# Attention: straight-line loops, x loaded two tiles in advance, the three-way softmax's reciprocal moved by one or two heads

### What does this kernel compute?

```python
def attention(x, Wq, Wk, Wv, Wo, rel_W, rel_b, logical_bias, gate_W, ...):  # x: (8, 1024, 256), 16 heads of 16
    q, k, v = (x @ W.T + b for each, reshaped to (b, s, 16, 16))
    attn_scores = jnp.einsum('bihd,bjhd->bhij', q, k) / scale
    li = x @ rel_W[:, :d].T
    lj = x @ rel_W[:, d:].T
    logits = li[:, :, None, :] + lj[:, None, :, :] + rel_b        # (b, s, s, 3)
    relation_probs = jax.nn.softmax(logits, axis=-1)              # the three-way softmax
    bias = jnp.einsum('bijk,hk->bhij', relation_probs, logical_bias)
    gate = jax.nn.sigmoid(x @ gate_W.T + gate_b)                  # (b, s, 16)
    attn_weights = jax.nn.softmax(attn_scores + gate * bias, axis=-1)
    out = jnp.einsum('bhij,bjhd->bihd', attn_weights, v).reshape(b, s, d)
    return out @ Wo.T + bo

x = x + attention(layernorm(x), ...)
x = x + fp8_linear(layernorm(x), ...)
x = x + mamba_block(layernorm(x), ...)
x = x + gated_mlp(x, ...)
```

### What does the change do?

The two inner loops over pairs of tiles become Python loops, so that their code is written out; the outer loop over pairs of batches stays a hardware loop. The x tile is loaded one tile earlier (one more load ahead of the loop, and a wait for the last loads at the end). In the relation softmax `act_y0` moves from head 8 to head 6 and `dve_y` from head 11 to head 10; on GpSimd the product of the Newton step, `pool_t`, moves between the two halves of `pool_f` for head 12.

```diff
--- before.py
+++ after.py
@@ -400,15 +400,22 @@
                 alone(pool, rel_y, t + 1, pool_own)
             nc.gpsimd.tensor_tensor(R[k][n][:], R[k][n][:], R2[:], ALU.mult).then_inc(p_ok, 1)
 
-        def pool_f(pool, t, k, h):
+        def pool_f_begin(pool, t, k, h):
             U = H * t + h
-            i = NPH * t + POOL_HEADS.index(h)
             r = rows_sb[h % NROW]
             alone(pool, p_ok, 2 * t + 2, pool_own)
             alone(pool, t_ok, 2 * U + 2, pool_own)
             nc.gpsimd.tensor_scalar(r[:], R[k][1][:], rho[:, h:h + 1], 0.0, ALU.mult, ALU.add).then_inc(fp_step, 1)
+
+        def pool_f_end(pool, t, k, h):
+            i = NPH * t + POOL_HEADS.index(h)
+            r = rows_sb[h % NROW]
             alone(pool, fp_step, i + 1, pool_own)
             nc.gpsimd.tensor_tensor(r[:], r[:], R[k][0][:], ALU.add).then_inc(fp_ok, 1)
+
+        def pool_f(pool, t, k, h):
+            pool_f_begin(pool, t, k, h)
+            pool_f_end(pool, t, k, h)
 
         def pool_gT(pool, p):
             alone(pool, eT_ok, p + 1, pool_own)
@@ -769,7 +776,7 @@
                 if start_i == 0:
                     for k in range(2):
                         body(eng, first + k, k, par, k, True, True, True, before=par if k else 1 - par)
-                with eng.Fori(1, NT // 2 - ends) as i:
+                for i in range(1, NT // 2 - ends):
                     for k in range(2):
                         body(eng, first + 2 * i + k, k, par, 2 * i + k, True, True, True, before=par)
                 for k in range(2 * ends):
@@ -786,7 +793,7 @@
                     pairs(b * NT, 0, par, b)
             for k in range(2):
                 body(eng, (B - 1) * NT + k, k, 1, k, False, True, True, before=1 if k else 0)
-            with eng.Fori(1, NT // 2 - 1) as i:
+            for i in range(1, NT // 2 - 1):
                 for k in range(2):
                     body(eng, (B - 1) * NT + 2 * i + k, k, 1, 2 * i + k, False, True, True, before=1)
             for k in range(2):
@@ -808,10 +815,11 @@
                 alone(sp, g_st, 128, sp_own)
                 sp_first_keys(sp, 1)
                 sp_parts(sp, NT)
+                sp_x(sp, NT + 1, 1)
 
             def body(sp, t, k, par, ib, pro, post, look, before, batch=None):
                 if pro:
-                    sp_x(sp, t + AHEAD, 1 - k)
+                    sp_x(sp, t + AHEAD + 1, k)
                 if look:
                     sp_q6(sp, t + 1, 1 - k)
                 if not isinstance(t, int) or t >= 2:
@@ -828,6 +836,7 @@
                 sp_xr(sp, TILES - 1)
                 sp_out(sp, TILES - 1)
                 sp.wait_ge(st, 16 * TILES)
+                sp.wait_ge(x_in_s, 16 * (TILES + 2))
 
             sp.sem_inc(parts_w, 16 * NT + 16)
             sp.sem_inc(x_in_s, 16 * NT)
@@ -869,11 +878,12 @@
                     pool_lo(pool, t - 1 + AHEAD)
                 if post:
                     pool_xrb(pool, t - 1)
-                pool_f(pool, t, k, 12)
+                pool_f_begin(pool, t, k, 12)
+                if look:
+                    pool_t(pool, t + 1)
+                pool_f_end(pool, t, k, 12)
                 if pro:
                     pool_ge(pool, t + NT)
-                if look:
-                    pool_t(pool, t + 1)
                 for n in range(2 * look):
                     pool_p(pool, t + 1, 1 - k, n)
                 if pro:
@@ -963,7 +973,7 @@
                         dve_v(dve, t + NT, 1 - par, ib)
                     if post and u == 7:
                         dve_norm(dve, t - 1)
-                    if look and u == 11:
+                    if look and u == 10:
                         dve_y(dve, t + 1)
                     if pro and u == 13:
                         dve_gate(dve, t + NT)
@@ -1093,7 +1103,7 @@
                         act_gate(act, t + NT, 1 - par, ib)
                     if pro and u == 8:
                         act_xT(act, t + AHEAD)
-                    if look and u == 8:
+                    if look and u == 6:
                         act_y0(act, t + 1)
                     if pro and u == 12:
                         act_d(act, t + AHEAD)
```

### Where does the old version spend its time?

One profiled execution on the slowest core, in us unless ns is written; L12 is line 12 of the kernel. 1 busy time (PEld: TensorE's weight loads), 2 busy tenths in 40 slices (PEclk: granted clock), 3 DMA queues, 4 the chain that ended last, 5 costly groups with the idle time before them and its releaser, 6 DMA issues. The chain is left out here.

```text
span 6218.6 us, 125297 instructions
## 1 busy us (share of the span) xinstructions
PE 5465.2 (88%) x40162; PEld 3538.9 (57%) x40162; DVE 4684.7 (75%) x6099; ACT 4429.8 (71%) x7069; POOL 3649.6 (59%) x2010
## 2 busy tenths in 40 slices
PE   6888888888888888888699969999999979999999
PEld 4666666666666666655444435555555546666665
DVE  7888889889888888888799849999999952221221
ACT  5999989899898998999566668888888841111111
POOL 4777777777777777777300029999999950000000
PEclk8999999999999999999899979999999999999999
DMA  2121121211212121120155565555555541111110
GB/s 71 28 47 29 27 47 30 45 27 29 46 27 47 28 42 31 28 44 17 38 182 193 207 216 182 195 202 200 205 196 198 183 148 34 34 50 34 34 34 11
DMA packets 461188, 538.63 MB, mean 87 GB/s; under 512 B 237520, under 2 KB 337616, under 8 KB 460640
## 3 DMA queue, kind: packets, MB, share of 16 engines
q1 hardware_dynamic: 460640, 531.62, 27.4%
HBM read 370.17 MB, written 161.35 MB: 85 GB/s over the span
## 5 line engine op out<-in xcount | busy, mean ns | idle before, releaser
L502 DVE CUSTOM_DVE_ANT_0 srow<-srow,ps_s,cur 128x1024 f32<-128x1024 f32 x1024 | 1305.5, 1275 | 249.5 <-PE ps_s L650 174.9
L579 ACT ACTIVATE srow<-srow,nmax 128x1024 f32<-128x1024 f32 x1024 | 1192.1, 1164 | 201.5 <-DVE nmax L502 189.7
L588 ACT COPY AT<-ps_t 128x512 f32<-128x512 f32 x2048 | 1105.5, 598 | 61.6 <-PE ps_t L661 60.7
L661 PEld LDWEIGHTS ps_t<-ident,srow 128*128 128x128 f32 x8192 | 959.9, 143 | 279.5 <-ACT AT L588 87.8
L661 PE MATMUL ps_t<-ident,srow 128*128 128x128 f32 x8192 | 1102.5, 278 | 12.6 <-ACT AT L588 8.4
L1977 POOL TENSOR_TENSOR c_hc<-c_hs,c_cs 128x1024 f32<-128x1024 f32 x432 | 1009.9, 2366 | 64.7 <-DVE c_hs L2079 62.6
L491 DVE SCALAR_TENSOR_TENSOR srow<-ps_p,rho,R 128x1024 f32<-128x1024 f32 x768 | 976.7, 1272 | 7.8 <-PE ps_t L661 4.5
L650 PE MATMUL ps_s<-K,Q 96*128 96x512 bf16 x2048 | 629.2, 389 | 402.0 <-DVE nmax L502 313.9
L1938 PE MATMUL c_ps_y<-c_hc,c_ident 128*128 128x512 f32 x2048 | 944.7, 594 | 30.0 <-POOL c_hc L1977 17.1
L2079 DVE TENSOR_TENSOR_SCAN c_hs<-c_da,c_pd 128x1024 f32<-128x1024 f32 x384 | 859.7, 2274 | 56.3 <-PE c_pd L1929 55.1
L2022 ACT ACTIVATE c_sT<-c_dxT,c_bT 128x256 f32<-128x256 f32 x1536 | 668.4, 494 | 108.9 <-PE c_pd L1929 98.7
(11 more groups left out here) (257 smaller groups left out, 8258.3 us busy)
## 6 DMA issues: line engine op xcount, KB each, us to landing
c_cs<-bc_d SPq DMA_DIRECT2D x256, 512.0 KB, 4.3
c_bs<-bc_d SPq DMA_DIRECT2D x64, 512.0 KB, 6.6
Q<-parts_d SPq DMA_DIRECT2D x384, 64.0 KB, 2.2
parts_d<-parts SPq DMA_DIRECT2D x57, 384.0 KB, 3.3
K<-parts_d SPq DMA_DIRECT2D x168, 128.0 KB, 4.3
sz_d<-b_sz SPq DMA_DIRECT2D x16, 1024.0 KB, 7.2
xv_d<-b_xv SPq DMA_DIRECT2D x16, 1024.0 KB, 8.5
dt_d<-b_ab SPq DMA_DIRECT2D x16, 1024.0 KB, 4.2
```

What stands on the lines that cost most here:

```text
L502: nc.vector.tensor_tensor_reduce(r[:], r[:], ps_s[:], cur[k][:, h:h + 1], BIG, ALU.add, ALU.min, nmax[:, h % NROW:h % NROW + 1]).then_inc( ...
L579: nc.scalar.activation(r[:], r[:], ACT.Exp, scale=-1.0, bias=nmax[:, h % NROW:h % NROW + 1]).then_inc(e_ok, 1)
L588: nc.scalar.copy(AT[h % NAT][:, HG * half:HG * half + HG, :], ps_t[:, half]).then_inc(at_ok, 1)
L661: last = nc.tensor.transpose(ps_t[:, half, i, :], rows_sb[h % NROW][:, j * P:(j + 1) * P], ident[:])
```

### How fast was the old version?

| | us |
|---|---|
| time, median of 3 runs | 6223.31 (6222.27 to 6227.41) |
| the profiled execution's own time | 6220.41 |
| its span in the trace | 6218.6 |

### What was expected?

VectorE's serial chain of the 16 heads was taken to set each attention tile. Savings of 40 (x loads) + 24 (loop edges) + 16 (reciprocal) = 80 us gave 6143 us, range 6085 to 6182 us.

### Faster or slower?

The kernel needs nearly the same time, 0.19% less.

| | before | after |
|---|---|---|
| median of 20 runs, us | 6223.22 | 6212.00 |
| ratio, 95% interval | | 0.9981 [0.9974, 0.9989] |
| span of the profiled execution, us | 6218.6 | 6215.1 |
| VectorE waiting for x, 440 to 2540 us | 40.4 us, 6 times | none |
| a regular tile, us | 45.05 | 45.90 |

The kernel became 11 us faster. The ratio leaves out one execution of each kernel that was far slower than the rest (13724 and 7176 us). The lengths are the distances between the first `RT<-Dj,cur` passes of neighbouring tiles on VectorE; a regular tile is one that neither waits for x nor stands behind a back edge, the point where a hardware loop jumps back to its start. Two savings and one loss stand side by side: the first tiles give 6 x 6.9 = 42 us, the tiles behind back edges 14 x 0.58 = 8 us, and nearly all of the other tiles are longer.

What follows compares the result with a forecast made beforehand.

Steps and rivals of the forecast that it cites:

- x loaded two tiles ahead: First tiles of the six middle batches: VectorE's wait for the x load, 40.4 us in all, disappears, saving 40 us.
- Fifteen back edges: Back edges of the pair loop: VectorE stands about 1.75 us at each; writing out saves 15 x 1.6 = 24 us.
- The reciprocal: Relation softmax: y fills VectorE's wait before head 11, mostly eaten by late scores; 0.25 us saved per tile, 16 us.
- The hold-up: ScalarE's two passes, 2.1 us, run ahead of the PSUM-freeing copies; scores of heads 10 and 11 come about 0.9 us late.
- The gap that y was to fill: VectorE's 1.43 us wait for scores before head 11; y of 1.22 us there saves up to 63 x 1.22 = 77 us.
- counter-case: Every tile: earlier logarithm delays scores 1.2 us beyond the filled gap, 76 us, giving 6260 us; chance of slower 0.02.
- idle time later in the tile: ScalarE, later in each tile: its idle time was the reason for thinking the 76 us loss unlikely.

### Why was the prediction wrong: ScalarE's early passes cost each tile 1.2 us, and y's new place gave back 0.35?

The main cause of the small gain: the change holds an improvement of 85 us and a loss of about 70 us, which comes from the moved reciprocal. The straight-line loops and the earlier x load alone ran in 6143 us (kernel before in the same session: 6228 us). With the moved reciprocal on top the kernel takes 6212 us; the moved reciprocal alone, without the other two, takes 6284 us. Within the reciprocal's move it is ScalarE's logarithm and exponential at head 6: with those alone moved, beside the two good parts, the kernel took 6235 instead of 6143 us. In what follows, y is VectorE's pass of the reciprocal, and a regular tile is one that waits for no x load and stands behind no back edge of a loop; it took 45.05 us before and 45.90 us after.

Point by point:

- **x loaded two tiles ahead, forecast 40 us saved: right in mechanism, a fifth too low.** With the loops written out the kernel took 6194 us, with the x loads as well 6143 us: 51 us. The six first tiles of a batch went from 53.7 to 45.5 us. No other wait took its place, as forecast. But in the kernel before such a tile was 8.4 us longer than a regular one, and the wait itself only 6.7 us: TensorE's granted clock fell to 0.50 in each of the six waits, and the first eight transposes after one took 1.91 instead of 1.04 us.
- **Fifteen back edges at 1.6 us, forecast 24 us: right in mechanism and per edge.** Such tiles shortened by 1.55 us. The runs give 34 us (ratio 0.9947, interval 0.9930 to 0.9964, that is 22 to 44 us); 27 us is what the traces show. Together the two parts were forecast at 64 us and gave 85 us, which hid a part of the loss below.
- **The reciprocal, forecast 16 us saved: wrong in sign, the step that failed.** It cost 56 us on the kernel before, and about 70 us on top of the other parts. The forecast was 0.25 us saved per tile: y fills a wait of VectorE worth 1.22 us, and ScalarE's early passes put the scores of heads 10 and 11 about 0.9 us late. The hold-up was seen rightly, but both sizes were off: it cost 1.2 us, and y's new place gave back 0.35 us. The range allowed for a loss of only some 20 us.
  1. The hold-up. With only ScalarE's passes early, TensorE issues the scores of both heads 1.2 us later than with the reciprocal in its old place. VectorE has a little slack before head 10 and waits 0.85 us there; before head 11 it has none and waits 1.70 us, where one wait of 1.43 us had stood. That is 1.12 us more, and the tile goes from 45.05 to 46.25 us. TensorE works in order: the late transposes of head 6 delay the product by V, the scores of head 10, the next transposes, another product and a projection, and these the scores of head 11.
  2. The gap that y was to fill could not be had for nothing. In its old place, between heads 11 and 12, y gave TensorE 1.2 us for a projection that stands ahead of the scores of head 13, and VectorE did not wait there. With y moved, the wait before head 11 does fall from 1.70 to 0.52 us, but a wait of 0.44 us appears before head 13. Also the first `RT<-Dj,cur` pass of a tile now takes 1.09 instead of 0.88 us. So moving y gives back 0.35 us per tile, not 1.22 us. This is the larger of the two misses. With ScalarE's passes cut to half their width, so that the waits before heads 10 and 11 vanish, the tile is still 45.13 us, and the kernel takes 6152 us: no better than with everything in its old place.
  3. The last batch, whose tiles do no layer norm and no projections for later rows, loses more: 44.9 us a tile instead of 42.9 us with the reciprocal in its old place. VectorE waits 1.57 to 3.52 us before head 10 there. In five of six tiles TensorE also fell to the half clock; the one tile that kept the full clock took 43.5 us. Of the 70 us the last batch accounts for 12, and 4 more are lost in the kernel's second tile (50.5 instead of 46.3 us).

The sum of a regular tile, against the kernel with the reciprocal in its old place: the three waits add to 1.77 us against 1.43 us (0.34 us more), and the first pass takes 0.2 us more. Some 0.15 us come from the two added waits: passes without a wait between them overlap by 0.08 us in the trace, and each wait takes that away. The remaining 0.15 us are smaller differences, 0.07 us of them in the wait before head 15.

The prediction's own counter-case, a net loss of 1.2 us in every tile by the early logarithm, named the true mechanism; the net loss was 0.85 us. The prediction gave a slower kernel a chance of 0.02 and left that loss outside its range, because ScalarE "has idle time later in the tile". It has; but the copies that TensorE waits for stand right behind the passes, and idle time later cannot repay a delay that has gone through TensorE into VectorE's chain.

What stays open: whether ScalarE's passes at head 7 would have been late enough to spare the scores and early enough for y at head 10; this wasn't tried. The half-width run makes a large gain doubtful, since y's new place won nothing even without the hold-up; but y ran beside a GpSimd pass there and took 0.74 us longer, and another place of the passes may meet GpSimd otherwise.

### What carries over to other kernels?

A wait of the bounding engine is worth filling only if what is put there leaves no hole where it came from: look at which later matmul group was issued in the shadow of the old place. When a pass is moved earlier on an engine that also empties PSUM for another in-order engine, follow the chain for two rounds (copies, transposes, next scores, next copies) and add up all waits, not the first. And when one change has separate parts, price each: here one moved pair of passes, worth a loss of 92 us by itself, covered up 85 us of gain.

### What did the runs show of the hardware?

**A back edge of a hardware loop costs TensorE's time twice.** Behind an edge in the kernel before, TensorE stood 3.25 us with no releaser in the trace, and then ran at the half clock for a while. Busy time of the engines behind that edge in the kernel before (PE, PEld, DVE, ACT, POOL, granted clock, DMA share, GB/s):

```profile
1391.00:1393.00 2.00, 0.99 (x5) 0.70 (x6) 1.06 (x2) 0.21 (x1) 0.00 (x0) 0.83 0.04 8
1393.00:1395.00 2.00, 2.00 (x19) 1.64 (x21) 2.00 (x3) 1.08 (x3) 0.00 (x0) 0.50 0.00 0
1395.00:1397.00 2.00, 2.00 (x29) 1.41 (x22) 2.00 (x3) 2.00 (x5) 1.22 (x1) 0.82 0.00 0
```

The granted clock is 0.50 (1.2 GHz) from 1393 to 1395 us, and eight transposes take 1.91 us there, 1.04 us elsewhere. With the loops written out both the stand and the slow stretch at that place are gone. The Trainium skill (Runtime: NRT & Kernel Launch, Instruction fetch mechanics) says that "Branching breaks sequential prefetch"; the trace agrees in the stand of 3.25 us, though no run here separates fetching from other costs of the branch.

**The wait for x had the same second price.** After VectorE's wait of 7.19 us for x in the kernel before, TensorE had stood 8.43 us, its granted clock was 0.50 from 836 to 846 us, and it went on slowly; the other five such waits show transposes of 1.91 or 1.92 us behind them too.

```profile
842.77 1.03 PE L650 MATMUL ps_s<-K,Q 96*128 96x512 bf16 x2 [8.43 <-DVE nmax L502]
843.60 1.91 PE L661 MATMUL ps_t<-ident,srow 128*128 128x128 f32 x8
```

**The same clock made the last batch lose more.** In five of the six tiles from 2678 to 2948 us TensorE's granted clock fell to 0.50 for some microseconds in or just behind a wait for ScalarE's copies. One of them, with a wait of 1.91 us:

```profile
2836.35 1.94 PE L668 MATMUL ps_t<-ident,srow 128*128 128x128 f32 x8 [1.91 <-ACT AT L595]
2838.22 1.51 PE L680 MATMUL ps_o<-AT,V 128*32 128x128 f32 x24
```

```profile
2836.00:2838.00 2.00, 1.65 (x8) 1.57 (x8) 1.36 (x3) 2.00 (x4) 2.00 (x2) 0.58 0.00 0
2838.00:2840.00 2.00, 2.00 (x28) 1.22 (x27) 0.00 (x0) 1.84 (x3) 1.58 (x1) 0.56 0.03 8
```

There VectorE waited 3.10 us before head 10. In the tile before it TensorE waited as long (1.93 us) and kept the full clock; VectorE waited 1.57 us, and that tile took 43.48 us, the other five 45.20 us in the mean. The slow clock thus doubled VectorE's wait for the same hold-up.

**VectorE and GpSimd seem to have stood in each other's way.** In the half-width run VectorE's y, with all operands in SBUF, took 1.96 us (1.95 us in the mean of 47 tiles) while GpSimd's addition of 2.39 us ran until 1393.95, and GpSimd's next pass over only 16 columns, 0.27 to 0.32 us elsewhere, took 1.24 us while y ran. Before the change y took 1.22 us with GpSimd idle. The Trainium skill (SBUF — State Buffer, SBUF: two separate sides) calls the port pair that these two engines share an exclusive lock, which the one that starts first keeps for its whole instruction; a VectorE pass with two SBUF inputs, as y is, needs it against a GpSimd pass that reads SBUF. The two long rows agree: y ends 1.09 us after the addition, the small pass just after y. No run here changes only this overlap.
